# The last stage moved into the expert tiles' block, with a token's two weighted rows side by side in DRAM

## The chip, the cores and the metric

The kernel runs on one core of a Trainium2 chip. The metric is the device time of one execution in microseconds (us). Before the change it was 1156.76 us, the median of 3 runs (1155.6 to 1159.92). The profile counts 16 DMA engines for the core. The program issues transfers from three queues: SP's and ACT's (plain transfers) and POOL's (transfers whose rows are addressed by a table of indices).

## The reference, cut to what matters

The program is a small vision transformer on 64 images. Patches become 37 tokens of 256 numbers for each image; an attention and a ternary feed-forward layer follow, then a second attention, and last a mixture of 16 experts in which each token goes to two:

```python
h = tok(x)                                  # 64 x 37 x 256
h = h + attn0(layernorm(h))
h = h + ternary_ffn(layernorm(h))
h = h + attn1(layernorm(h))
xt = layernorm(h)                           # 2368 tokens
w, idx = top_k(softmax(xt @ Wr + br), 2)    # two experts of 16 for each token
w = w / sum(w)
o = gelu(xt @ W1[e] + b1[e]) @ W2[e] + b2[e]
h = h + xt + w[0] * o[idx[0]] + w[1] * o[idx[1]]
```

The change touches how the last line is put together: the sum of a token's base row `h + xt` and its two weighted expert rows.

## The kernel before, in words

The program has three phases, each written engine by engine. `setup_embed` loads and prepares weights, makes the tokens and stores them in DRAM (`h0`). `tower` runs the layers on blocks of 8 images, 8 x 37 = 296 tokens. A block lies in SBUF as 99 partitions x 3 columns, so 297 places, of which the last is no token. For each block the tower stores the base rows `h + xt` in `base_d` (24 columns x 99 rows x 256) and the normalised rows in `xn_d`. Beside it the routing finds each token's two experts, and writes for each of its two pairs a tag (row to read, row to write, weight) into that expert's buckets in `tags_d`.

`experts` then works through 52 tiles of 128 pairs. POOL gathers the 128 token rows of a tile from `xn_d` (line 1557, four buffers). TensorE turns them and runs the two layers (lines 1608, 1617, 1630), ACT does the Gelu (1655), DVE adds the bias (1751), ACT multiplies each row by its weight (1663), and POOL scatters the 128 rows to `weighted_d` at the rows that the tags give (1575). The first weighted rows of all tokens lie in the first `24 * 99` rows of `weighted_d`, the second ones in the next `24 * 99`. Meanwhile SP loads the experts' weights one transfer after another (1544, 1547), and after them all base rows with one transfer, 99 partitions x 24 runs of 1 KB (1551).

The order of the work is that of the code: every engine has its own list, and waits on semaphores. The last stage is a second block of `experts`. A block begins on every engine only when all five have ended the one before; POOL ends its list by waiting until its scatters have landed. In the last block SP and ACT each load, for each of the 8 blocks of images, 99 partitions x 3 runs of 1 KB (line 1774), DVE adds both to the base rows (1789, 99 x 768 each), and ACT stores the result in two transfers, 99 partitions x 2 runs and 98 partitions x 1 run (1801, 1804), since place 297 isn't stored.

Two details matter further on. The tags' second entry is a table of the host, `tag_rows`, so where a weighted row goes in `weighted_d` is a matter of numbers. And in `setup_embed` SP writes zeros over the 16 places of `weighted_d` that no token fills (line 378), ahead of two loads of image data (line 514).

Of the kernel before, what the change touches and what calls it, by code (L numbers as in the profile page):

```python
# [23 lines left out]
BF16 = mybir.dt.bfloat16  # L24
U32 = mybir.dt.uint32
I32 = mybir.dt.int32
ALU = mybir.AluOpType
# [8 lines left out]
D = 256  # L36
# [6 lines left out]
E, EH = 16, 512  # L43
# [8 lines left out]
J = 3  # L52
# [23 lines left out]
XROWS = COLS * R  # L76
BATCHES = ((0, (ITERS - 1) * CTX * J), ((ITERS - 1) * CTX * J, J), (((ITERS - 1) * CTX + 1) * J, J))
BR = 3 * T


class Bag:
# [64 lines left out]
def build(nc, d, out):  # L146
# [5 lines left out]
    with ExitStack() as ctx:  # L152
        def sb(name, shape, dt=F32):
            return ctx.enter_context(nc.sbuf_tensor(name, shape, dt))
        k = Bag()
        k.ident = sb("ident", [P, P])
        k.ident_bf = sb("ident_bf", [P, P], BF16)
        k.ones = sb("ones", [P, P])
        k.ones_bf = sb("ones_bf", [P, P], BF16)
        r = k.route = Bag()  # L160
        most = max(n for lo, n in BATCHES)
        r.pr, r.pr2, r.ta, r.tb = (sb("route_" + n, [R, most, E]) for n in ("probs", "rest", "a", "b"))
        r.oh = [sb(f"choice{n}", [R, most, E]) for n in range(2)]
        r.both = sb("both", [R, most, E], BF16)
        r.red, r.m1, r.m2, r.top = (sb("route_" + n, [R, most]) for n in ("red", "m1", "m2", "top"))
        r.dest = [sb(f"dest{n}", [R, COLS], U32) for n in range(2)]
        r.tags = sb("tags", [R, COLS, 2, TAG])
        r.rank, r.run = sb("rank", [R, E]), sb("run", [R, E])
        r.upto, r.upto_bf = sb("upto", [R, R]), sb("upto_bf", [R, R], BF16)
        r.valid, r.spare = sb("valid", [R, COLS]), sb("spare", [R, 2, COLS])  # L170
        k.logits = sb("logits", [R, COLS, E])
        k.ps = ctx.enter_context(nc.psum_tensor("ps", [P, 8, 512], F32))
        with ExitStack() as tower_ctx:
            def sbt(name, shape, dt=F32):
                return tower_ctx.enter_context(nc.sbuf_tensor(name, shape, dt))
            k.half = sbt("half", [P, J])
            k.attn = []
            for l in range(2):
                a = Bag()
                a.w = sbt(f"attn_w{l}", [P, 4, 2, D])  # L180
                a.qb, a.kb, a.vb = (sbt(f"attn_{n}b{l}", [P, 2]) for n in "qkv")
                a.ob = sbt(f"attn_ob{l}", [P, D])
                a.bias = sbt(f"score_bias{l}", [BR, 2, HT // 2], BF16)
                a.vbm = sbt(f"attn_vbm{l}", [P, 2, GH])
                k.attn.append(a)
            k.rot = sbt("rot", [P, P])
            k.cos, k.sin = sbt("cos", [P, T]), sbt("sin", [P, T])
            k.head_mask = sbt("head_mask", [P, QH])
            k.value_mask = sbt("value_mask", [GK, H])
            k.feat_mask = sbt("feat_mask", [P, 2, GH])  # L190
            k.ident3 = sbt("ident3", [BR, PR], BF16)
            k.eps3, k.minus3 = sbt("eps3", [P, J]), sbt("minus3", [P, J])
            k.w1 = sbt("w1", [P, 2, FH], BF16)
            k.w2 = sbt("w2", [P, MH, D], BF16)
            k.wunit = sbt("wunit", [P, 2])
            k.conv = sbt("conv", [P, MH, 4])
            k.wr = sbt("wr", [P, 2, E])
            k.br = sbt("br", [P, E])
            phase(nc, setup_embed, d, k, h0, xn_d, tags_d, weighted_d)
            phase(nc, tower, k, h0, base_d, xn_d, tags_d)  # L200
        phase(nc, experts, d, k, base_d, xn_d, tags_d, weighted_d, out)


def route_signals(sem):
# [99 lines left out]

def setup_embed(nc, ctx, sem, d, k, h0, xn_d, tags_d, weighted_d):
    def sb(name, shape, dt=F32):
        return ctx.enter_context(nc.sbuf_tensor(name, shape, dt))

# [57 lines left out]
    def fill_dram(sp):  # L368
# [6 lines left out]
        sp.dma_start(h0[B * T:B * T + P, :], zero[:, :]).then_inc(filled, 16)  # L375
        sp.dma_start(xn_d[XROWS:XROWS + P, :], zero[:, :]).then_inc(filled, 16)
        sp.dma_start(tags_d.rearrange("(a b) n -> a (b n)", b=P), d.tags_init).then_inc(filled, 16)
        sp.dma_start(weighted_d[0:2 * COLS * R, :].rearrange("(a b) n -> a b n", b=J * R)[:, J * R - 1, :],
                     zero[0:2 * NB, :]).then_inc(filled, 16)

    def store_small(sp):

# [126 lines left out]
    with nc.Block() as block:  # L509
        @block.sync  # L510
        def _(sp):
# [27 lines left out]
            body(EITERS - 1, True)  # L539
            for c in cs:  # L540
                sp.wait_ge(c.stored, 16 * stores(c, EITERS))
            sp.wait_ge(filled, 16 * 5)
            sp.wait_ge(split_out, 16 * 3)

        @block.scalar
# [941 lines left out]
def experts(nc, ctx, sem, d, k, base_d, xn_d, tags_d, weighted_d, out):  # L1487
    def sb(name, shape, dt=F32):
# [2 lines left out]
    ew1 = sb("ew1", [P, E, 2, EH])  # L1491
    ew2 = sb("ew2", [P, E, EH // P, D])
    eb2 = sb("eb2_all", [P, E, D])
    base = sb("base", [R, COLS, D])
    tile_b1 = sb("tile_b1", [P, EH // P, TILES])
    tile_expert, tile_loads = sb("tile_expert", [1, TILES], I32), sb("tile_loads", [1, TILES], I32)
    x_rows, to_rows = sb("x_rows", [P, TILES], U32), sb("to_rows", [P, TILES], U32)
    weight = sb("pair_weight", [P, TILES])
    before_base = base[:, :, :].rearrange("p c n -> p (c n)")
    b1_rows, expert_no, tile_no = before_base[0:E, 0:EH], sb("expert_no", [E, 1]), sb("tile_no", [1, TILES])  # L1500
    nt, na, nb_ = sb("n_tiles", [1, E]), sb("tiles_a", [1, E]), sb("tiles_b", [1, E])
    bucket0 = sb("bucket0", [1, E])
    tile_cmp, tile_first = (before_base[0:1, a:a + TILES * E].rearrange("p (t e) -> p t e", e=E)
                            for a in (EH, EH + TILES * E))
    tile_sum, tile_float, tile_row = (sb(n, [1, TILES]) for n in ("tile_sum", "tile_float", "tile_row"))
    tile_is, bucket_of = sb("tile_is", [E, TILES]), sb("bucket_of", [TILES, 1], U32)
    tile_tags = before_base[0:TILES, EH + 2 * TILES * E:EH + 2 * TILES * E + P * TAG]
    ew1_loaded, ew2_loaded, eb_loaded, t_loaded = (sem(n) for n in ("ew1_loaded", "ew2_loaded", "eb_loaded", "t_loaded"))
    base_in = sem("base_in")
    step, experts_known, rows_known, row_turned = (sem(n) for n in ("step", "experts_known", "rows_known", "row_turned"))  # L1510
    row_ready, tile_spread, tile_chosen, tile_b1_mm = (sem(n) for n in ("row_ready", "tile_spread", "tile_chosen",
                                                                        "tile_b1_mm"))
# [2 lines left out]
    sig = route_signals(sem)  # L1515
    k.route.bank = [ps[:, 0, :]]
    lo, n_cols = BATCHES[2]
    tables = [(tile_no[:, :], d.tile_no), (bucket0[:, :], d.bucket_start[0:1, :]), (b1_rows[:, :], d.b1),
              (expert_no[:, :], d.expert_no)]

# [12 lines left out]
    xb = [sb(f"mx{n}", [P, D]) for n in range(XB)]  # L1533
    x_in = [sem(f"x_in{n}") for n in range(XB)]

    with nc.Block() as block:
        @block.sync
        def _(sp):
# [9 lines left out]
                if e == 0:  # L1548
                    sp.dma_start(eb2[:, :, :], d.b2.unsqueeze(0).broadcast_to([P, E, D])).then_inc(eb_loaded, 16)
            sp.wait_ge(tags_ready, 3)  # L1550
            sp.dma_start(base[:, :, :], base_d.rearrange("c r n -> r c n")).then_inc(base_in, 16)
            sp.wait_ge(base_in, 16)

        @block.gpsimd
        def _(g):
# [13 lines left out]
            for i in range(TILES):  # L1569
                c = cs[i % 2]  # L1570
                if i + XB < TILES:
# [2 lines left out]
                g.wait_ge(c.o_ready, i // 2 + 1)  # L1574
                g.indirect_dma_start(weighted_d, bass.IndirectOffsetOnAxis(ap=to_rows[:, i:i + 1], axis=0),  # L1575
                                     c.o[:, :], None).then_inc(c.o_out, 16)
            for c in cs:
                g.wait_ge(c.o_out, 16 * (TILES // 2))

        @block.tensor  # L1580
        def _(t):
# [64 lines left out]
        def _(a):  # L1646
# [20 lines left out]
            for i in range(TILES):  # L1667
                gelu(i)
                if i > 0:
                    weigh(i - 1)  # L1670
            weigh(TILES - 1)

        @block.vector
        def _(v):
# [83 lines left out]
            for i in range(TILES):  # L1758
# [1 line left out]
                    fixed_w1(i + 2)  # L1760
                    turned_x(i + 2)
                add_b2(i)


    taken = ew1[0:R, :, :, :].rearrange("p e f n -> p (e f n)")
    got = [[taken[:, (2 * b + n) * J * D:(2 * b + n + 1) * J * D] for n in range(2)] for b in range(NB)]
    got_in = [sem(f"got_in{b}") for b in range(NB)]
    added, stored = sem("added"), sem("out_stored")
    out_rows = out.rearrange("b t n -> (b t) n")
    last_rows = NT - (J - 1) * R  # L1770
    with nc.Block() as block:
        def load(eng, b, n):
            rows = (n * COLS + J * b) * R
            eng.dma_start(got[b][n].rearrange("p (j n) -> p j n", j=J),  # L1774
                          weighted_d[rows:rows + J * R, :].rearrange("(j p) n -> p j n", p=R)).then_inc(got_in[b], 16)

        @block.sync
        def _(sp):
            for b in range(NB):
                load(sp, b, 0)  # L1780
            sp.wait_ge(stored, 16 * 2 * NB)

        @block.vector
        def _(v):
            for b in range(NB):
                sums = base[:, J * b:J * b + J]
                v.wait_ge(got_in[b], 32)
                for n in range(2):
                    v.tensor_tensor(sums, got[b][n].rearrange("p (j n) -> p j n", j=J), sums, ALU.add)\  # L1789
                        .then_inc(added, 1)  # L1790
                    if n == 0:
                        v.wait_ge(added, 2 * b + 1)

        @block.scalar
        def _(a):
            for b in range(NB):
                load(a, b, 1)
            for b in range(NB):
                a.wait_ge(added, 2 * b + 2)
                start = NT * b  # L1800
                a.dma_start(out_rows[start:start + (J - 1) * R, :].rearrange("(j p) n -> p j n", p=R),
                            base[:, J * b:J * b + J - 1, :]).then_inc(stored, 16)
                start += (J - 1) * R
                a.dma_start(out_rows[start:start + last_rows, :], base[0:last_rows, J * b + J - 1, :])\
                    .then_inc(stored, 16)

def shape_constants():  # L1810
# [43 lines left out]
    rows = (np.arange(COLS)[None, :, None] * R + np.arange(R)[:, None, None]).astype(f)  # L1854
    tag_rows = np.zeros((R, COLS, 2, TAG), f)
    tag_rows[:, :, :, 0] = rows
    tag_rows[:, :, :, 1] = rows + XROWS * np.arange(2)[None, None]
    t["tag_rows"] = tag_rows
    tags = np.zeros((TAGS, TAG), f)
    tags[:, 0] = XROWS  # L1860
# [59 lines left out]
```

## Time and profile before

| | |
|---|---|
| median of 3 runs | 1156.76 us |
| the profiled execution | 1161.45 us |
| its span, first to last instruction | 1159.0 us |
| TensorE busy (matmul) | 818.3 us, 71% of the span |
| DVE, ACT, POOL busy | 690.3, 452.9, 304.3 us |
| setup and embedding | about 0 to 100 us of the span |
| tower | to about 880 us |
| experts' tiles | about 880 to 1117 us |
| last stage | 1128 to 1159 us |

The span is shorter than the execution, which includes what lies before the first and after the last instruction. The engines' busy shares are averages over stages of different kinds: in the tower and the tiles TensorE is busy most of the time, while in the last stage it does nothing, and DVE and the DMA engines do all the work.

### The profile page before, as it was taken

What the parts mean: (1) busy time and instruction counts of PE and PEld (TensorE: products, weight loads), DVE (VectorE), ACT (ScalarE), POOL (GpSimd) and SP (SyncE); (2) the same over time, 40 slices, a digit from 0 to 9 for tenths busy, and PEclk for the clock granted to TensorE, in tenths of its full rate; (3) what the DMA queues carried; (4) which work ended last, traced back from release to release, by engine and by line L of the source; (5) the groups of instructions that cost most, each with busy time, mean ns of one, the idle gap of its engine ahead of it and who ended that gap; (6) DMA issues with size and microseconds to landing.
All of it is one profiled execution on the core that took longest, in us unless ns stands there. A gap on an engine that the chain in (4) does not pass through costs nothing. (4 is left out here: it accounts for less than half of the span.)

```text
span 1159.0 us, 18384 instructions
## 1 busy us (share of the span) xinstructions
PE 818.3 (71%) x6591; PEld 676.5 (58%) x6591; DVE 690.3 (60%) x1526; ACT 452.9 (39%) x1030; POOL 304.3 (26%) x374
## 2 busy tenths in 40 slices
PE   7675587289986389896399887289311599999940
PEld 6564466167765277674277765267210588999940
DVE  3587296967587966677876488867404233333415
ACT  1220244644544654544554544644100243444420
POOL 1443310020500020600020600020673344555510
PEclk9787698589898599998589888589655799999985
DMA  8531000000010000100000100000005886222217
GB/s 286 169 127 32 31 22 1 1 1 2 22 44 1 0 1 2 36 29 2 0 1 2 43 1 2 0 1 1 22 22 169 268 271 194 74 71 72 69 34 250
DMA packets 54773, 68.88 MB, mean 59 GB/s; under 512 B 9570, under 2 KB 46594, under 8 KB 54414
## 3 DMA queue, kind: packets, MB, share of 16 engines
q1 hardware_dynamic: 37468, 46.10, 12.2%
q0 software_dynamic: 6576, 13.79, 4.0%
q10 hardware_dynamic: 10642, 7.83, 2.2%
q8 instruction: 55, 0.90, 0.3%
q14 instruction: 32, 0.26, 0.1%
HBM read 50.69 MB, written 17.36 MB: 59 GB/s over the span
## 5 line engine op out<-in xcount | busy, mean ns | idle before, releaser
L1089 POOL TENSOR_TENSOR t_var<-t_mv,eps 99x3 f32<-99x3 f32 x32 | 6.2, 194 | 556.0 <-DVE t_mv L847 555.6
L1277 PE MATMUL ps<-t_xt,attn_w 128*128 128x296 f32 x384 | 111.1, 442 | 4.6 <-DVE t_region L855 3.5
L1617 PE MATMUL ps<-mxt,mw 128*128 128x128 f32 x832 | 103.8, 279 | 0.0
L1617 PEld LDWEIGHTS ps<-mxt,mw 128*128 128x128 f32 x832 | 99.6, 196 | 0.1
L1630 PE MATMUL ps<-ew,mht 128*128 x416 | 98.3, 380 | 0.8 <-ACT mht L1655 0.8
L1277 PEld LDWEIGHTS ps<-t_xt,attn_w 128*128 128x128 f32 x384 | 76.4, 205 | 32.0 <-issue 6.0
L1155 ACT ACTIVATE t_xh<-t_h,t_shift,t_rstd 99x256 f32<-99x256 f32 x72 | 38.0, 590 | 109.9 <-POOL t_shift L1096 109.9
L1630 PEld LDWEIGHTS ps<-ew,mht 128*128 128x128 f32 x416 | 75.1, 190 | 9.1 <-issue 1.0
L1357 PEld LDWEIGHTS ps<-t_v,t_pt 111*64 111x64 f32 (+1 forms) x1536 | 71.2, 125 | 11.8 <-issue 6.2
L1655 ACT ACTIVATE mht<-ps,tile_b 128x128 f32<-128x128 f32 x208 | 59.3, 369 | 46.7 <-PE ps L1617 46.6
L1357 PE MATMUL ps<-t_v,t_pt 111*64 111x51 f32 (+3 forms) x1536 | 76.9, 214 | 0.6
L1575 POOL DMA_INDIRECT weighted_d<-mo,to_rows x52 | 51.7, 995 | 94.8 <-ACT mo L1663 94.8
L1190 ACT ACTIVATE t_pt<-ps 111x404 f32<-111x404 f32 (+1 forms) x128 | 46.9, 422 | 66.5 <-PE ps L1345 66.5
L1270 PE MATMUL ps<-ident,t_xh 99*128 99x99 f32 x144 | 27.8, 324 | 60.4 <-ACT t_xh L1155 58.5
L1737 DVE COPY mw<-ew 128x1024 f32 x52 | 36.1, 694 | 55.2 <-issue 46.3
L1751 DVE TENSOR_TENSOR mob<-ps,eb_all 128x256 f32<-128x256 f32 x52 | 22.1, 424 | 75.7 <-PE ps L1630 75.7
L577 PE MATMUL ps<-wc,x 128*128 128x257 f32 x216 | 53.4, 409 | 12.0 <-DMA x<-in_x 12.0
L1270 PEld LDWEIGHTS ps<-ident,t_xh 99*128 99x128 f32 x144 | 19.4, 181 | 68.7 <-ACT t_xh L1155 67.9
L885 DVE TENSOR_REDUCE t_mx<-ps 101x16 f32<-101x592 f32 x64 | 49.3, 770 | 16.5 <-PE ps L1332 15.8
L1345 PE MATMUL ps<-ident,t_sc 101*111 101x101 f32 x384 | 51.9, 272 | 9.8 <-DVE t_v L875 7.9
L1178 ACT ACTIVATE t_region<-ps,attn_vbm,feat_mask 128x296 f32<-128x296 f32 x96 | 49.0, 610 | 20.9 <-PE ps L1277 20.9
L1184 ACT ACTIVATE t_sc<-t_sc 101x592 f32<-101x592 f32 x64 | 43.5, 692 | 34.0 <-DVE t_sc L887 33.9
(218 smaller groups left out, 1818.4 us busy)
## 6 DMA issues: line engine op xcount, KB each, us to landing
ew<-in_W SPq DMA_DIRECT2D x32, 512.0 KB, 4.7
x<-in_x SPq DMA_DIRECT2D x6, 1152.0 KB, 8.3
t_h_in<-tokens_d SPq DMA_DIRECT2D x8, 297.0 KB
base_d<-t_qf SPq DMA_DIRECT2D x8, 297.0 KB
xn_d<-t_xh SPq DMA_DIRECT2D x8, 297.0 KB
base<-base_d SPq DMA_DIRECT2D x1, 2376.0 KB
ew<-weighted_d SPq DMA_DIRECT2D x8, 297.0 KB
ew<-weighted_d ACTq DMA_DIRECT2D x8, 297.0 KB
```

The costliest lines, as they stand in the source:

```text
L577: t.matmul(ps[0:P, 4 * c.s + j, 0:D + 1], c.x[:, i, P * j:P * j + P], wc[:, i, :], start=(i == 0), stop=(i == KF - 1))
L885: v.tensor_reduce(mx, scores, AX.X, ALU.max).then_inc(c.sem["row_max"], 1)
L1178: vr = a.activation(c.vr[:, f, :, r, :], c.ps[:, 2 + f, 0:NT].rearrange(images, i=NI), ACT.Identity, bias=k.attn[l].vbm[:, f, r:r + 1], sc ...
L1190: pt = a.activation(c.pt[:, g:g + n, 0:PR], src, ACT.Copy)
L1270: tr = t.transpose(c.ps[:, f, R * j:R * j + R], c.xh2[n % 2][:, j, P * f:P * f + P], k.ident[0:R, 0:R])
L1277: mm = t.matmul(c.ps[:, bank, 0:NT], w[:, which, i, P * f:P * f + P], c.xt[:, i, 0:NT], start=(i == 0), stop=(i == 1))
L1345: tr = t.transpose(c.ps[0:GK, 2 + g // 4, PR * (g % 4):PR * (g % 4 + 1)], c.sc2[0:PR, q % 2, group_col(g):group_col(g) + GK], k.ident[0:PR ...
L1357: mm = t.matmul(c.ps[64 * i:64 * i + m, 3, Y0 + DV * h:Y0 + DV * (h + n)], c.pt[:, g, 64 * i:64 * i + m], c.v[:, 2 * (q % NPAIR) + i, h:h ...
L1575: g.indirect_dma_start(weighted_d, bass.IndirectOffsetOnAxis(ap=to_rows[:, i:i + 1], axis=0), c.o[:, :], None).then_inc(c.o_out, 16)
L1617: mm = t.matmul(c.ps[:, 1, P * m:P * m + P], c.w1[:, f, P * m:P * m + P], c.xt[:, f, :], start=(f == 0), stop=(f == 1))
L1630: mm = t.matmul(c.ps[:, 3, 0:D], c.ht[:, f, :], ew2[:, bass.ds(e, 1), f, :].rearrange("p o n -> p (o n)"), start=(f == 0), stop=(f == EH / ...
L1655: h = a.activation(c.ht[:, m, :], c.ps[:, 1, P * m:P * m + P], ACT.Gelu, bias=tile_b1[:, m, i:i + 1])
```

## The change

The second block of `experts` is gone; what it did stands at the end of the lists of the first. SP and ACT wait there for the scatters (POOL no longer does), SP loads the blocks 0, 2, 4 and 6, ACT the blocks 1, 3, 5 and 7, DVE adds after its last tile, and ACT stores.

The layout of the last stage is another one. `tag_rows` now puts a token's two weighted rows in the rows 2t and 2t + 1 of `weighted_d`. A partition takes four tokens in one run (`RUN = 4`), so that a block of 296 tokens lies on 74 partitions (`LANES = 74`). One load brings 74 partitions x one run of 8 KB, both weighted rows of four tokens, and one store takes 74 partitions x one run of 4 KB. The base rows are loaded accordingly, as 74 partitions x 8 runs of 4 KB. The pad place isn't loaded any more, and the zeros for it in `setup_embed` are gone. The routing's scratch tables move from the part of SBUF that is held throughout to the tower's, with a second, smaller set in `experts`; what is computed with them is the same.

```diff
+RUN = 4
+LANES = NT // RUN
...
-        sp.dma_start(weighted_d[0:2 * COLS * R, :].rearrange("(a b) n -> a b n", b=J * R)[:, J * R - 1, :],
-                     zero[0:2 * NB, :]).then_inc(filled, 16)
...
-    base = sb("base", [R, COLS, D])
+    base = sb("base", [LANES, NB, RUN, D])
...
+    def load_weighted(eng, b):
+        rows = 2 * J * R * b
+        eng.dma_start(both_ways[:, b, :, :, :].rearrange("p r s n -> p (r s n)"),
+                      weighted_d[rows:rows + 2 * NT, :].rearrange("(p m) n -> p (m n)", p=LANES))\
+            .then_inc(got_in[b], 16)
...
-            sp.dma_start(base[:, :, :], base_d.rearrange("c r n -> r c n")).then_inc(base_in, 16)
+            sp.dma_start(base[:, :, :, :], base_d.rearrange("(b c) r n -> b (c r) n", b=NB)[:, 0:NT, :]
+                         .rearrange("b (p r) n -> p b r n", r=RUN)).then_inc(base_in, 16)
             sp.wait_ge(base_in, 16)
+            for c in cs:
+                sp.wait_ge(c.o_out, 16 * (TILES // 2))
+            for b in range(0, NB, 2):
+                load_weighted(sp, b)
+            sp.wait_ge(stored, 16 * NB)
...
-            for c in cs:
-                g.wait_ge(c.o_out, 16 * (TILES // 2))
...
             weigh(TILES - 1)
+            for c in cs:
+                a.wait_ge(c.o_out, 16 * (TILES // 2))
+            for b in range(1, NB, 2):
+                load_weighted(a, b)
+            for b in range(NB):
+                a.wait_ge(added, 2 * b + 2)
+                a.dma_start(out_rows[NT * b:NT * b + NT, :].rearrange("(p r) n -> p r n", r=RUN),
+                            base[:, b, :, :]).then_inc(stored, 16)
...
+            v.wait_ge(base_in, 16)
             for b in range(NB):
-                sums = base[:, J * b:J * b + J]
-                v.wait_ge(got_in[b], 32)
+                v.wait_ge(got_in[b], 16)
                 for n in range(2):
-                    v.tensor_tensor(sums, got[b][n].rearrange("p (j n) -> p j n", j=J), sums, ALU.add)\
+                    v.tensor_tensor(base[:, b, :, :], both_ways[:, b, :, n, :], base[:, b, :, :], ALU.add)\
                         .then_inc(added, 1)
...
-    tag_rows[:, :, :, 1] = rows + XROWS * np.arange(2)[None, None]
+    tag_rows[:, :, :, 1] = 2 * rows + np.arange(2)[None, None]
```

On ACT, the end of the list before; `mht` and `mo` are a tile's hidden and weighted rows, `ew` the SBUF space into which the weighted rows are loaded, `base` the sums:

```order
L1655 ACTIVATE mht<-ps,tile_b 128x128 x4
L1663 ACTIVATE mo<-mob,pair_weight 128x256 x2
L1536 UNCONDITIONAL_BRANCH
L1794 UNCONDITIONAL_BRANCH
L1774 DMA ew<-weighted_d 99x3x256 x8
L1801 DMA out<-base 99x2x256
L1804 DMA out<-base 98x256
```

The last two rows come eight times. And the end of ACT's list now:

```order
L1674 ACTIVATE mht<-ps,tile_b 128x128 x4
L1682 ACTIVATE mo<-mob,pair_weight 128x256 x2
L1547 DMA ew<-weighted_d 74x2048 x4
L1697 DMA out<-base 74x1024 x8
L1551 UNCONDITIONAL_BRANCH
```

The two branches ahead of the loads, from block to block, are gone; eight loads became four and sixteen stores eight, of 74 partitions each. On SP, the end of the list before, from the last weights on:

```order
L1544 DMA ew<-in_W 128x2x512
L1547 DMA ew<-in_W 128x4x256
L1551 DMA base<-base_d 99x24x256
L1536 UNCONDITIONAL_BRANCH
L1777 UNCONDITIONAL_BRANCH
L1774 DMA ew<-weighted_d 99x3x256 x8
L1771 UNCONDITIONAL_BRANCH
```

And the same place now:

```order
L1559 DMA ew<-in_W 128x2x512
L1562 DMA ew<-in_W 128x4x256
L1566 DMA base<-base_d 74x8x1024
L1547 DMA ew<-weighted_d 74x2048 x4
L1551 UNCONDITIONAL_BRANCH
```

The base load keeps its place behind the weights; the loads of the weighted rows follow it without a branch.

## Rows read from the trace of the kernel before

**Rows 1.** Chain of waits from 1100 us on: start, length, what.

```profile
1128.11 0.34 ACTq L1774
...
1134.16 13.74 DMA ew<-weighted_d
```

**Rows 2.** Stretches: PE, PEld, DVE, ACT, POOL busy, then PEclk, DMA share, GB/s.

```profile
1118.00:1120.00 2.00, 0.00 (x0) 0.00 (x0) 0.00 (x0) 0.00 (x0) 0.00 (x0) 0.73 0.00 0
1120.00:1128.00 8.00, 0.00 (x0) 0.00 (x0) 0.00 (x0) 0.00 (x0) 0.00 (x0) 0.50 0.00 0
...
1134.00:1136.00 2.00, 0.00 (x0) 0.00 (x0) 1.19 (x2) 0.00 (x0) 0.00 (x0) 0.50 0.75 264
...
1157.00:1158.00 1.00, 0.00 (x0) 0.00 (x0) 0.00 (x0) 0.00 (x0) 0.00 (x0) 0.50 0.28 96
1158.00:1159.00 1.00, 0.00 (x0) 0.00 (x0) 0.00 (x0) 0.00 (x0) 0.00 (x0) 0.50 0.00 0
```

**Rows 3.** Timeline, last tile to the loads: start, length, engine, work.

```profile
1116.10 0.97 POOL L1575 DMA_INDIRECT weighted_d<-mo,to_rows  x1 [0.76 <-ACT mo L1663]
1128.10 9.14 SPq L1774 DMA_DIRECT2D ew<-weighted_d  x8
```

**Rows 4.** DMA issues from 1116 to 1120 us: last, us from issue to landing.

```profile
weighted_d<-mo,to_rows POOLq DMA_INDIRECT x1, 2.4
```

**Rows 5.** DMA packets from 1128 to 1159 us.

```profile
DMA packets 7496, 7.29 MB, mean 235 GB/s; under 512 B 376, under 2 KB 7496, under 8 KB 7496
```

**Rows 6.** DMA packets from 1128 to 1138 us, loads alone.

```profile
DMA packets 2093, 2.08 MB, mean 208 GB/s; under 512 B 66, under 2 KB 2093, under 8 KB 2093
```

**Rows 7.** DMA from 60.95 to 61.90 us; the queue: packets, MB, share of 16 engines.

```profile
DMA packets 17, 0.02 MB, mean 20 GB/s; under 512 B 1, under 2 KB 17, under 8 KB 17
...
q1 hardware_dynamic: 17, 0.02, 6.8%
...
score_bias<-rel_part SPq DMA_DIRECT2D x1, 42.8 KB
```

**Rows 8.** DMA from 885.5 to 892.5 us.

```profile
DMA packets 715, 2.85 MB, mean 407 GB/s; under 512 B 82, under 2 KB 340, under 8 KB 588
...
q1 hardware_dynamic: 676, 2.84, 99.5%
```

**Rows 9.** GB/s from 940 to 958 us, in 40 slices.

```profile
GB/s 296 96 178 323 309 228 137 178 109 305 387 391 301 225 309 391 398 232 314 328 423 219 207 57 278 348 414 291 125 214 287 364 337 234 200 275 376 423 330 178
```

**Rows 10.** SP's queue, 850 to 1159 us: waits, us in total, times, longest.

```profile
SPq L1536 <- DMA base<-base_d: 16.1, 1, 16.1
```

**Rows 11.** Timeline of PE around the base load.

```profile
957.20 1.89 PE L1630 MATMUL ps<-ew,mht 128*128 x8
...
961.39 1.89 PE L1630 MATMUL ps<-ew,mht 128*128 x8
965.87 0.69 PE L1608 MATMUL ps<-ident,mx 128*128 128x128 f32 x2 [2.58 <-DMA mx<-xn_d,x_rows]
...
969.27 1.89 PE L1630 MATMUL ps<-ew,mht 128*128 x8
...
973.01 1.89 PE L1630 MATMUL ps<-ew,mht 128*128 x8
```

**Rows 12.** Timeline of the setup.

```profile
40.34 0.58 SPq L378 DMA_DIRECT2D weighted_d<-zero  x1
...
40.97 2.82 SPq L514 DMA_DIRECT2D x<-in_x  x2
...
49.74 2.51 PE L577 MATMUL ps<-wc,x 128*128 128x257 f32 x5 [6.36 <-DMA x<-in_x]
```

**Rows 13.** Line 1789: ns min/median/max, first and last start us, forms.

```profile
L1789 DVE TENSOR_TENSOR base<-ew,base x16: 948/958/959, 1133.3 to 1150.8; 99x768 f32<-99x768 f32 x16
```

More of the change, by code:

```diff
@@ L160, in build @@
         r = k.route = Bag()
[L161 to L165, printed above, removed]
         r.dest = [sb(f"dest{n}", [R, COLS], U32) for n in range(2)]
@@ L175, in sbt @@
                 return tower_ctx.enter_context(nc.sbuf_tensor(name, shape, dt))
+            route_space(sbt, k, max(n for lo, n in BATCHES))
             k.half = sbt("half", [P, J])
@@ L198, in build, with route_space @@
             k.br = sbt("br", [P, E])
-            phase(nc, setup_embed, d, k, h0, xn_d, tags_d, weighted_d)
+            phase(nc, setup_embed, d, k, h0, xn_d, tags_d)
             phase(nc, tower, k, h0, base_d, xn_d, tags_d)
         phase(nc, experts, d, k, base_d, xn_d, tags_d, weighted_d, out)
+def route_space(sb, k, most):
+    r = k.route
+    r.pr, r.pr2, r.ta, r.tb = (sb("route_" + n, [R, most, E]) for n in ("probs", "rest", "a", "b"))
+    r.oh = [sb(f"choice{n}", [R, most, E]) for n in range(2)]
+    r.both = sb("both", [R, most, E], BF16)
+    r.red, r.m1, r.m2, r.top = (sb("route_" + n, [R, most]) for n in ("red", "m1", "m2", "top"))
 def route_signals(sem):
@@ L303, in route_gpsimd, with setup_embed @@
                                  r.tags[:, col, i, :], None).then_inc(sig["scattered"], 16)
-def setup_embed(nc, ctx, sem, d, k, h0, xn_d, tags_d, weighted_d):
+def setup_embed(nc, ctx, sem, d, k, h0, xn_d, tags_d):
     def sb(name, shape, dt=F32):
@@ L541, in _ @@
                 sp.wait_ge(c.stored, 16 * stores(c, EITERS))
-            sp.wait_ge(filled, 16 * 5)
+            sp.wait_ge(filled, 16 * 4)
             sp.wait_ge(split_out, 16 * 3)
@@ L1498, in experts @@
     weight = sb("pair_weight", [P, TILES])
-    before_base = base[:, :, :].rearrange("p c n -> p (c n)")
+    before_base = base[:, :, :, :].rearrange("p b r n -> p (b r n)")
     b1_rows, expert_no, tile_no = before_base[0:E, 0:EH], sb("expert_no", [E, 1]), sb("tile_no", [1, TILES])
@@ L1505, in experts @@
     tile_sum, tile_float, tile_row = (sb(n, [1, TILES]) for n in ("tile_sum", "tile_float", "tile_row"))
+    both_ways = ew1[0:LANES, :, :, :].rearrange("p e f n -> p (e f n)").rearrange("p (b r s n) -> p b r s n", b=NB, r=RUN,
+                                                                                s=2)
     tile_is, bucket_of = sb("tile_is", [E, TILES]), sb("bucket_of", [TILES, 1], U32)
@@ L1508, in experts @@
     ew1_loaded, ew2_loaded, eb_loaded, t_loaded = (sem(n) for n in ("ew1_loaded", "ew2_loaded", "eb_loaded", "t_loaded"))
-    base_in = sem("base_in")
+    base_in, added, stored = sem("base_in"), sem("added"), sem("out_stored")
+    got_in = [sem(f"got_in{b}") for b in range(NB)]
+    out_rows = out.rearrange("b t n -> (b t) n")
     step, experts_known, rows_known, row_turned = (sem(n) for n in ("step", "experts_known", "rows_known", "row_turned"))
@@ L1517, in experts @@
     lo, n_cols = BATCHES[2]
+    route_space(lambda name, *form: sb("last_" + name, *form), k, n_cols)
     tables = [(tile_no[:, :], d.tile_no), (bucket0[:, :], d.bucket_start[0:1, :]), (b1_rows[:, :], d.b1),
@@ L1762, in _ @@
                 add_b2(i)
[L1765 to L1778, printed above, removed]
-            for b in range(NB):
[L1780 to L1785, printed above, removed]
-                sums = base[:, J * b:J * b + J]
-                v.wait_ge(got_in[b], 32)
+            v.wait_ge(base_in, 16)
+            for b in range(NB):
+                v.wait_ge(got_in[b], 16)
                 for n in range(2):
-                    v.tensor_tensor(sums, got[b][n].rearrange("p (j n) -> p j n", j=J), sums, ALU.add)\
+                    v.tensor_tensor(base[:, b, :, :], both_ways[:, b, :, n, :], base[:, b, :, :], ALU.add)\
                         .then_inc(added, 1)
@@ L1792, in _ @@
                         v.wait_ge(added, 2 * b + 1)
[L1794 to L1805, printed above, removed]
 def shape_constants():
```

## The prediction

> **What bounds the kernel now.** I read the chain of waits at the end of the span first, then the stretches there, then the DMA packets, and then went back to every other place that the change touches. The chain from 1100 us on is one long transfer: the loads of the weighted rows, the adds and stores behind them [rows 1]. The stretches show why. From 1118 to 1128 us nothing moves: no engine and no DMA is busy. Then the DMA runs at one steady rate, 264 GB/s at a share of 0.75 of its 16 engines, until it falls off between 1157 and 1158, and 1.1 us later the span ends [rows 2]. DVE is idle most of that time. So the tail has two parts, an empty one between two blocks and one bound by the DMA engines in use.
>
> How many engines are in use is the point of this case, and packets tell it. The loads move in runs of 1 KB; what is under 512 B in that stretch can only be the marks by which a DMA engine reports its share of a transfer done. From 1128 to 1138 us there are 66 marks and 2.08 MB, of which one load is 0.304 MB [rows 6]: six loads ended, a seventh under way, so 11 marks for each load of 99 rows. Over the whole tail there are 376 [rows 5]: 24 transfers of 99 rows at 11 are 264, and the 112 left belong to 8 stores of 98 rows, 14 each. Neither uses 16. In the setup, 37 rows are stored (line 388, 1184 B a row): 17 packets in 0.95 us, 1 of them a mark, at 6.8% of the engines, where one engine of 16 is 6.25% [rows 7]. So 99 = 9 x 11 runs on 11 engines, 98 = 7 x 14 on 14, 37 on one. Each time it is the largest divisor of the number of rows, up to 16.
>
> **The change part by part.** *The empty stretch goes.* The last scatter is issued at 1116.10 [rows 3] and lands 2.4 us later [rows 4], at 1118.5; the first load is issued at 1128.10 [rows 3]. SP and ACT now wait for that landing themselves, so the loads start 9.6 us earlier. What waits behind them is only the last stage. POOL has nothing left to do.
>
> *The transfers.* 74 is 2 x 37, and its largest divisor up to 16 is 2. By the pattern each load, each store and the base load run on two DMA engines. Bytes hardly change: 8 x 74 x 8 KB = 4.85 MB in, 8 x 74 x 4 KB = 2.42 MB out, 7.27 MB against 7.29 now [rows 5].
>
> The rate of one engine: now 264 / 11 = 24.0 GB/s with 1 KB runs [rows 2, 6]. With 16 engines full (99.5%) and runs up to 16 KB it is 407 / 16 = 25.4 [rows 8], and the best slice elsewhere gives 423 / 16 = 26.4 [rows 9]. Runs of 8 and 4 KB stand nearer to the second, so I take 25.4, two engines 50.8 GB/s: 7.27 MB take 143.1 us (137.7 at 26.4, 151.5 at 24.0). Now, 7.29 MB at 264 are 27.6 us of the 29.8 from 1128.1 to 1157.9, so 2.2 us go into start and end; I keep these.
>
> The Trainium skill, "DMA: Bandwidth & Descriptors", section "Why a DMA increments its semaphore by 16 and not by 1", states what the three cases suggest: the number of engines is the largest k up to 16 that divides the slowest dimension of both sides; by it 74 rows give 2, and the 143.1 us stand. The trace agrees for 99, 98 and 37 rows; for 74 no row here shows it.
>
> *SP's and ACT's loads share these two engines.* Now the two queues load at once, and the share is 0.75 [rows 2]; two separate sets of 11 wouldn't fit into 16, and a load spread over all 16 would show near 1.0. So both queues start from the same engines, and splitting the loads over two queues buys nothing.
>
> *DVE and the store order.* An add of 99 x 768 takes 958 ns [rows 13]; for 74 x 1024 I scale by 1024 / 768 to 1.28 us, 16 of them 20.4 us, beside 143 us of transfers. I count nothing: while the last block's two adds run (2.6 us), the stores of earlier blocks still queue behind ACT's loads. Without that cover it would be 2.6.
>
> *The base load.* It hides behind the tiles, but not quite: SP waits 16.1 us for it [rows 10], and meanwhile TensorE's second layers start at 957.20, 961.39, 969.27 and 973.01, where the undisturbed step is the last, 3.74 us. That is 0.45 + 4.14 = 4.6 us lost, TensorE waiting for gathered rows once for 2.58 us [rows 11]. So gathers share DMA engines with it, and a gather has landed only when its slowest share has. On two engines the base load takes 2.42 MB / 50.8 = 47.7 us, three times as long, and its packets are 4 KB instead of 1. Bounds: no loss at all, if two slow engines of 16 don't hold a gather up (4.6 us gained), and all 47.7 lost (43 more than now). The nearest row gives 4.6 x 47.7 / 16.1 = 13.6; since one packet of 4 KB ahead of a gather's holds it four times as long, I take 20, 15 more than now. The load still ends near 1020 us, ahead of the tail.
>
> *The setup.* SP no longer issues the zeros, 0.58 us just ahead of two loads of image data, for one of which TensorE waits 6.36 us [rows 12]. I take 0.6 us gained (0 if the loads' own bytes set that time). The routing's other buffers and the interleaved rows change no instruction's size: nothing.
>
> **The sum**, in the profiled execution: 1118.5 + 2.2 + 143.1 + 1.1 (last packet to the end of the span) + 15 - 0.6 = 1279.3 us of span, where it is 1159.0. With the 2.45 us outside the span, 1281.7 against 1161.45, so 120.3 us more. The profiled execution is 4.7 us above the median of the runs, 1156.76; 1156.76 + 120.3 gives **1277 us**.
>
> **The rivals.**
>
> *The transfers spread widely* (the faster side). If long runs are dealt out to many engines whatever the number of rows, then the first term is all that counts: 1118.5 + 2.2 + 7.27 MB at 264 GB/s (27.5) + 1.1 - 0.6 = 1148.7, 1146 on the median; at 407 GB/s, 1137. For it: fewer and larger runs, and 407 GB/s are possible [rows 8]. Against it: 37 rows of one run each, the same form, stayed on one engine [rows 7]. It decides from some 8 engines on: with the 9.6 us gained, 7.27 MB may take 37.2 us, which is 195 GB/s. The Trainium skill, same page, section "Rules for kernel authors", asks for transfers of a MiB or more on 128 partitions, and one load grows from 0.3 to 0.6 MB; by that alone the tail would come out on this side. No run here shows it for 74 rows.
>
> *SP and ACT get different pairs.* Then ACT's pair carries half of the loads and all stores, 2.42 + 2.42 MB, 95.5 us: 47.6 less, 1229 us. Against it is the share of 0.75.
>
> *The base load starves the tiles.* If gathers hardly pass a queue of 4 KB packets, all 47.7 us are lost: 28 more than I take, 1305 us. For it: a gather is one of the few things that TensorE already waits for there [rows 11]. Against: the tiles went on at more than half of their pace.
>
> **How the numbers follow.** Two engines and a base load that slows the tiles: 0.73, with its own range 1252 to 1293 (fast rate and no base loss: 143.1 - 5.4, and 20 less; slow rate and some more loss). Starving 0.13, different pairs 0.06, wide spread 0.06, and 0.02 for what lies between the latter and no change. The range is 1252 to 1314, the upper end with 151.5 us of transfers and the base load's full bound; it leaves out the two last rivals. What a measurement of this kernel can tell from no change is 0.5%, 6 us: faster 0.06, within it 0.01, slower 0.93.
>
> **What would show it.** Right: loads that start near 1119 us plus what the base load cost; about two marks for each load and store, 32 in the tail; a DMA share near 0.13 and some 51 GB/s from there to the end; the wait for the base load near 50 us, with a stretch of slower tiles after 958. Wrong: a tail share above 0.5 (wide spread), 0.25 and 100 GB/s while loads run (different pairs), or even steps of 3.7 us after 958 (no base loss).

## The result and the profile after

The changed kernel takes 1261.7 us (median of 6 runs, 1258.9 to 1262.4) against 1157.9 us before (6 runs): 1.089 times as long, with a 95% interval of 1.087 to 1.091. In what follows "after" is the execution of the changed kernel that was profiled: 1262.37 us, a span of 1260.4 us.

The chain of waits from the last scatter on (start, length, what), which answers to [rows 1, 3, 4]:

```profile
1116.97 2.41 DMA weighted_d<-mo,to_rows
1119.38 0.02 issue
1119.39 0.03 SPq L1570
...
1119.77 48.51 DMA ew<-weighted_d
1168.28 0.02 issue
1168.30 1.23 DVE base L1794
```

The empty stretch is gone: the last scatter lands at 1119.38, and SP issues the first load 0.08 us later, where 12.0 us lay between the scatter's issue and the loads before [rows 3]. But the next link of the chain is the wait for one load, 48.5 us from its issue to its landing, with the other loads on the same DMA engines; before it was 13.7 [rows 1]. The stretches show what the transfers run at (columns as in [rows 2]):

```profile
1121.00:1140.00 19.00, 0.00 (x0) 0.00 (x0) 0.00 (x0) 0.00 (x0) 0.00 (x0) 0.50 0.13 50
1140.00:1213.00 73.00, 0.00 (x0) 0.00 (x0) 14.40 (x12) 0.00 (x0) 0.00 (x0) 0.50 0.13 53
1213.00:1258.50 45.50, 0.00 (x0) 0.00 (x0) 4.80 (x4) 0.00 (x0) 0.00 (x0) 0.50 0.13 53
1258.50:1260.40 1.90, 0.00 (x0) 0.00 (x0) 0.00 (x0) 0.00 (x0) 0.00 (x0) 0.50 0.02 9
```

A share of 0.13 at 50 to 53 GB/s, flat for 137 us, whether loads run alone, loads beside stores, or stores alone. 0.13 of 16 engines is two engines, at some 26 GB/s each. Before, the same bytes had 0.75 and 264 GB/s [rows 2]. The packets say the same (DMA from 1119.4 to 1260 us; the queues' rows: packets, MB, share of 16 engines):

```profile
DMA packets 1216, 7.27 MB, mean 52 GB/s; under 512 B 32, under 2 KB 32, under 8 KB 624
...
q10 hardware_dynamic: 912, 4.85, 8.4%
q1 hardware_dynamic: 304, 2.42, 4.2%
```

1216 packets instead of 7496 [rows 5], and 32 marks: two for each of 8 loads and 8 stores. The packets became fewer and longer, and the DMA engines that carry them became two. The marks are the surer count of engines: before, the share of 0.75 would be 12 of 16 where the marks give 11, and one stretch further down shows a share of 1.06.

DVE's adds take 1220 ns each and wait 83 us in all for loads (line 1794 alone, as [rows 13]; the row under it is idle time of DVE and times):

```profile
L1794 DVE TENSOR_TENSOR base<-ew,base x16: 1212/1220/1222, 1145.5 to 1217.4; 74x1024 f32<-74x1024 f32 x16
...
  DMA ew<-weighted_d: 83.0, 4
```

Where the 101.4 us of span went, by four points of the two timelines:

| Stretch | before, us | after, us | difference |
|---|---|---|---|
| start to the first gathered tile on TensorE | 909.1 | 904.3 | -4.8 |
| from there to the last scatter's issue | 207.0 | 212.7 | +5.6 |
| last scatter's issue to the first load | 12.0 | 2.5 | -9.5 |
| first load to the end of the span | 30.9 | 140.95 | +110.05 |

The last two rows are the change's two halves. The first two are small, and differ from execution to execution, as the runs below show.

### The profile page after: what moved, and what is told of

The parts are those of the page before. It is cut to its first block and busy times, and to the rows that moved or that the text cites. A ratio compares the mean times of both kernels' runs of the same rounds, so it can differ in the third digit from the quotient of the medians.

```text
span 1260.4 us, 18356 instructions
## 1 busy us (share of the span) xinstructions
PE 819.1 (65%) x6591; PEld 673.6 (53%) x6591; DVE 697.6 (55%) x1526; ACT 452.1 (36%) x1030; POOL 305.1 (24%) x374
## 5 line engine op out<-in xcount | busy, mean ns | idle before, releaser
L1361 PEld LDWEIGHTS ps<-t_v,t_pt 111*64 111x64 f32 (+1 forms) x1536 | 71.2, 125 | 11.8 <-issue 6.1
L1794 DVE TENSOR_TENSOR base<-ew,base 74x1024 f32<-74x1024 f32 x16 | 19.2, 1219 | 83.3 <-DMA ew<-weighted_d 83.0
```

The source lines that it names most:

```text
L1361: mm = t.matmul(c.ps[64 * i:64 * i + m, 3, Y0 + DV * h:Y0 + DV * (h + n)], c.pt[:, g, 64 * i:64 * i + m], c.v[:, 2 * (q % NPAIR) + i, h:h ...
```

## The experiments

**The move into the block alone.** The kernel before, with its 99-row layout; only the stage is moved.

```diff
+            for c in cs:
+                sp.wait_ge(c.o_out, 16 * (TILES // 2))
+            for b in range(NB):
+                load(sp, b, 0)
+            sp.wait_ge(stored, 16 * 2 * NB)
...
-            for c in cs:
-                g.wait_ge(c.o_out, 16 * (TILES // 2))
```

> The old layout (99 partitions, 1 KB runs) and the zeros in the setup stay; only the last stage is moved into the tiles' block. If the empty stretch between the blocks is a price of the block change alone, the loads start some 0.1 us after the last scatter has landed, the tail keeps its 30.9 us, and the time falls by 9.6 us, to about 1148 us. Rival: what fills the stretch (fetching the code of the last stage, say) comes back at the same place; then it stays near 1158 us.

1148.68 us (4 runs), a ratio to before of 0.9929 (0.9908 to 0.9951). Its timeline at the end of the tiles:

```profile
1112.67 0.97 POOL L1591 DMA_INDIRECT weighted_d<-mo,to_rows  x1 [0.76 <-ACT mo L1677]
1115.15 2.29 ACTq L1544 DMA_DIRECT2D ew<-weighted_d  x4
1115.16 2.18 SPq L1544 DMA_DIRECT2D ew<-weighted_d  x4
```

2.5 us from the last scatter to the loads, as after, and 30.6 us from the loads to the end, as before (30.9). By the ratio the move is worth 8.2 us (5.7 to 10.7), and the loss lies in the 74 rows.

**Pieces of 64 and 10 rows, pieces of 37 rows.** The changed kernel, with loads and stores cut by rows; the first also cuts the base load.

```diff
+CUTS = ((0, 64), (64, LANES))           # first kernel; the second: ((0, 37), (37, 74))
...
-        eng.dma_start(both_ways[:, b, :, :, :].rearrange("p r s n -> p (r s n)"),
+        for p0, p1 in CUTS:
+            eng.dma_start(both_ways[p0:p1, b, :, :, :].rearrange("p r s n -> p (r s n)"),
```

> The changed kernel, with every load, store and the base load cut into 64 and 10 partitions, so that the same runs of 8 and 4 KB go in transfers of 64 and 10 rows. If the number of engines is the largest divisor of the rows up to 16, 64 rows take 16 engines and 10 rows 10: an engine has at most 5 runs of a load's 74, 0.49 MB in the tail instead of 3.64, 19 us at 26 GB/s instead of 139; marks rise from 2 to 26 for each block's load and for its store, 416 in the tail. Time about 1140 us (1134 to 1148). Rival: the long runs, or two weighted rows side by side, are what is slow; then the tail stays near 140 us and the time near 1262.

> The changed kernel, with every load and store of the last stage cut into two of 37 partitions; the base load is left at 74. If 37 rows go to one engine, and to the same one each time, 7.27 MB pass through one engine at 26 GB/s: 279 us instead of 139, about 1400 us in all, at a DMA share near 0.065 and 26 GB/s. Rival: a transfer's engines are dealt in turn, or by the partitions, so that the two halves run on two engines: about 1262 us, as the changed kernel. A second rival, that more and smaller transfers spread better: below 1262.

Pieces of 37 rows: 1396.3 us (one run). All of them share one engine; a stretch of its tail:

```profile
1200.00:1300.00 100.00, 0.00 (x0) 0.00 (x0) 9.60 (x8) 0.00 (x0) 0.00 (x0) 0.50 0.06 26
```

0.06 is 1/16. Twice as many transfers in flight, on two queues, and half the rate: what counts is the divisor, and every transfer starts from the same engine.

Pieces of 64 and 10 rows: 1160.02 us (10 runs), ratio 1.0015 (1.0003 to 1.0026). The loss is gone but the forecast gain did not come. DMA over its tail, and a stretch in it:

```profile
DMA packets 1600, 7.28 MB, mean 189 GB/s; under 512 B 416, under 2 KB 416, under 8 KB 1008
```

```profile
1124.00:1128.00 4.00, 0.00 (x0) 0.00 (x0) 0.00 (x0) 0.00 (x0) 0.00 (x0) 0.50 1.00 188
```

416 marks are 16 pairs of 16 + 10: the number of engines came out as expected. All 16 engines are busy (1.00), and yet carry 188 GB/s, 11.8 each instead of 26. A busy share of 1.00 is no proof of a full rate. Something other than the number of engines limited these transfers: long runs in DRAM, or the 64 neighbouring partitions on the chip's side.

**Which of the two: shorter runs, or spread partitions.** Both start from the pieces of 64 and 10 rows. One loads 1 KB at a time, the other puts the 64 rows on every second partition (0 to 126), the 10 on odd ones; its base load also fills the odd partitions that hold no token, which lies ahead of the tail.

```diff
+            for s in range(2):                                   # 1 KB runs
+                eng.dma_start(both_ways[p0:p1, b, :, s, :], ...[p0:p1, :, s, :])
```

```diff
+CUTS = ((0, 64, 0, 2), (64, LANES, 1, 2))                        # every second partition
...
+            eng.dma_start(both_ways[q0:q0 + q * (p1 - p0):q, b, :, :, :].rearrange("p r s n -> p (r s n)"),
```

> The kernel with transfers of 64 and 10 rows on partitions 0 to 73, but each load is cut in two, the first and the second rows of the tokens, so that a partition takes 4 runs of 1 KB from each instead of one of 8 KB. If it is the partitions that hold the loads at 190 GB/s, they stay there: a tail of 36 to 42 us. Rival: long runs collide in DRAM; then runs of 1 KB bring at least the 264 GB/s of the kernel before, and a tail of 30 us or less.

> The kernel with transfers of 64 and 10 rows (it had a tail of 38 us at 190 GB/s with all engines busy), with the 64 rows on the even partitions 0 to 126 and the 10 on odd ones, instead of on partitions 0 to 73. Rows, runs and addresses in DRAM are the same. DVE adds on 128 partitions, and the base load also fills the odd partitions that hold no token, so its tile stage is a few us slower; the tail is what is looked at. If 64 neighbouring partitions are reached through half of SBUF's ways in, the spread partitions use all of them: loads at 350 to 400 GB/s, a tail of 20 to 25 us. Rival: reading long runs from DRAM with 16 engines at once is what is slow: 190 GB/s and 37 us again.

DMA over the tail with 1 KB runs (1164.51 us, one run), in 40 slices:

```profile
GB/s 0 43 293 193 193 193 193 145 98 171 197 191 192 190 207 121 185 199 197 198 191 210 123 193 231 269 280 143 206 90 295 271 254 270 226 214 8 210 89 0
```

Still mostly 190 to 199 GB/s while the loads run (slices 4 to 24, with dips down to 98; stores join from the 13th on). On every second partition (1150.19 us, one run):

```profile
1124.00:1128.00 4.00, 0.00 (x0) 0.00 (x0) 3.16 (x3) 0.00 (x0) 0.00 (x0) 0.50 0.97 309
1128.00:1132.00 4.00, 0.00 (x0) 0.00 (x0) 3.93 (x5) 0.00 (x0) 0.00 (x0) 0.50 1.06 322
```

The same bytes, rows, runs and engines, and 309 to 322 GB/s instead of 188. So it is where the rows lie on the partitions. Each of these two kernels ran once; 309 against 188 is a gap far above what executions differ by. The Trainium skill, "SBUF — State Buffer", section "Door 1: The DMA port swizzle (why `[64,N]` ≈ `[32,N]`)", states the reason: partitions 0 to 63 reach 8 of 16 ports, with 196 GB/s measured for a transfer of 1 MiB. The trace agrees, with 188; by the bits that the page says choose the port, the even partitions reach all 16, and the rows above show them faster.

**Full width, two ways.** Each image's tokens are halved, one half on partitions 0 to 63, the other on 64 to 127. The first kernel loads the halves apart, SP the lower, ACT the upper; the second loads 128 rows at once, and cuts the base load into 32 pieces that follow one another. The lines are from the second kernel:

```diff
-                      weighted_d[rows:rows + 2 * NT, :].rearrange("(p m) n -> p (m n)", p=LANES))\
...
+    lanes_d = weighted_d[0:P * 2 * HALVES[0][1], :].rearrange("(p m) n -> p (m n)", p=P)
...
+            eng.dma_start(both_ways[0:lanes, t0:t1, :, :].rearrange("p r s n -> p (r s n)"),
+                          lanes_d[0:lanes, 2 * D * t0:2 * D * t1]).then_inc(got_in[b], 16)
...
+                        sp.dma_start(base[B * h + NI * b:B * h + NI * b + NI, t0:t1, :], rows[:, at + t0:at + t1, :])
...
+                        sp.wait_ge(base_in, 16 * pieces)
```

> The changed kernel with another layout of the last stage: an image on each of 64 partitions, tokens 0 to 18 on partitions 0 to 63 and tokens 19 to 36 on 64 to 127, four chunks of 4 or 5 tokens. Every load and store has 64 rows, with runs of 6 to 10 KB and 3 to 5 KB; the base load is 16 transfers of 8 rows. If 64 rows take 16 engines, 7.27 MB move at 380 to 410 GB/s, 18 to 19 us, with 2 us of start and 1 us of end a tail of some 22 us from the last scatter's landing: about 1139 us (1134 to 1146). If the rows side by side are slow by themselves, over 1160.

> The layout with an image's 37 tokens on two partitions, but with 128 rows in one load: the weighted rows lie in DRAM in the order of the partitions (38 rows for each), so four loads of 128 rows with runs of 8 to 10 KB, and one of 64 rows with 2 KB; stores of 64 rows as in the run before. The base load is 32 transfers of 8 rows, one after another, so that little of it stands ahead of a gather. If partitions set the rate, 128 of them in one transfer bring 350 to 400 GB/s for the loads (they had 250), a tail of 21 to 24 us, and with a tile stage as in the kernel before a time of 1138 to 1143 us. If DRAM holds long runs back, loads stay at 250 GB/s and the time near 1147.

The second kernel differs in two things, the width of a load and the pieces of the base load; the tail shows the one, the tiles the other. Halves apart: 1152.89 us (7 runs), ratio 0.9947 (0.9921 to 0.9973). It missed 1139 by two terms. Its tail took 29.7 us instead of 22, at a mean of 244 GB/s, two transfers of 64 neighbouring partitions side by side; and while its base load ran, 16 transfers issued at once with runs of up to 19 KB, TensorE once waited 10.2 us for a gather. TensorE's waits for gathered rows in the tiles (total, times, longest), this kernel first, 128 rows at once second:

```profile
PE ps L1645 <- DMA mx<-xn_d,x_rows: 19.9, 7, 10.2
```

```profile
PE ps L1655 <- DMA mx<-xn_d,x_rows: 7.9, 6, 5.5
```

128 rows at once: 1137.23 us (6 runs), ratio 0.9825 (0.9797 to 0.9853), the fastest kernel of this case, 20.6 us below before. After the start of its base load TensorE waits 0.2 us for a gather; whether the shorter runs or the one-after-another order spares it the long wait, these two kernels don't tell. Its stretches while loads run:

```profile
1114.00:1118.00 4.00, 0.00 (x0) 0.00 (x0) 0.94 (x1) 0.00 (x0) 0.00 (x0) 0.50 1.00 425
1118.00:1122.00 4.00, 0.00 (x0) 0.00 (x0) 3.93 (x4) 0.00 (x0) 0.00 (x0) 0.50 1.01 417
```

The same share of 1.00 as with 64 rows, and 2.3 times the rate. Its tail is 25.2 us from the first load (1108.8) to the end of the span, where 21 to 24 were expected.

**The zero rows.** The changed kernel with the setup's 16 zero rows kept.

```diff
+        sp.dma_start(weighted_d[0:2 * COLS * R, :].rearrange("(a b) n -> a b n", b=J * R)[:, J * R - 1, :],
+                     zero[0:2 * NB, :]).then_inc(filled, 16)
```

> The changed kernel with the 16 rows of zeros written in the setup as before (16 rows that the scatters write over later). If their issue of 0.58 us on SP stands on the path, the time rises by 0.6 us over the changed kernel's 1261.7, and by up to 2.9 us if the whole difference at the end of the tower in the two traces came from it. Rival: nothing measurable, as starts of the tiles differ by some 3 us between executions anyway: 1260 to 1263.

1261.62 us (6 runs), ratio to before 1.0892 (1.0863 to 1.092), against 1261.7 without them: nothing that a measurement can tell.

**The base load.** The term of the forecast that was furthest off. Once it reads 1 KB runs in four transfers of 74 rows (two engines still), once it is two transfers of 37 rows (one engine).

```diff
+            for r in range(RUN):
+                sp.dma_start(base[:, :, r, :], ....rearrange("b (p r) n -> p b r n", r=RUN)[:, :, r, :])
```

```diff
+BASE_CUTS = ((0, LANES // 2), (LANES // 2, LANES))
...
+                sp.dma_start(base[p0:p1, :, :, :], ....rearrange("b (p r) n -> p b r n", r=RUN)[p0:p1])
```

> The changed kernel, with its base load cut into four transfers of 74 rows that read one 1 KB run per partition and group instead of 4 KB runs; everything else as changed. It still sits on 2 DMA engines and moves the same 2.42 MB, but in 2368 packets of 1 KB (four times the packets of 4 KB). The question is the term of the forecast that was mis-sized: the losses that the gathers of token rows take while this load runs (8.3 us after, 4.6 before, 20 forecast). Theory A, the gathers queue behind single long packets on these two engines: the longest wait of TensorE for mx falls from 2.5 to about 1 us and the sum of its losses to 4 to 5 us; the tail is unchanged, time 1258 (1255 to 1262). Theory B, what counts is how long two engines are kept busy, whatever the packets: the losses stay at 8 to 9 us, time 1262 (1260 to 1266). Rival, more packets take longer (1 KB packets come at less than 26 GB/s of an engine): the load takes over 55 us, and the losses rise above 10 us, time 1264 or more.

> The changed kernel, with its base load cut into two transfers of 37 rows: each is on one DMA engine, by the run with 37-row loads on the same one, so that the load lasts about 2.42 MB / 26.2 GB/s = 92 us, from 954 to about 1046. Tail unchanged. Theory B (what counts is how long an engine is kept busy): the losses of TensorE's waits for gathered rows run on for 92 us instead of 48 and double, from 8.3 to about 16, time 1269 (1266 to 1274). Rival C (what counts is how many of the 16 engines, hence rows of each gather, the load holds): with one engine instead of two half of the rows of a gather are delayed, but a gather ends with its last row, so the longest wait is unchanged and only the time is longer: the same as B; if the two engines' delays add up instead, the loss per microsecond halves and the sum stays at 8 us, time 1262 (1260 to 1265).

1258.28 and 1265.86 us, one run each; after itself ranges over 3.4 us, so times alone tell little, and the answer is read from TensorE's waits while the load runs. The timeline of PE after, which answers to [rows 11]:

```profile
953.17 1.89 PE L1649 MATMUL ps<-ew,mht 128*128 x8
...
957.08 1.89 PE L1649 MATMUL ps<-ew,mht 128*128 x8
...
961.49 0.44 PE L1627 MATMUL ps<-ident,mx 128*128 128x128 f32 x2 [2.52 <-DMA mx<-xn_d,x_rows]
...
975.55 0.44 PE L1627 MATMUL ps<-ident,mx 128*128 128x128 f32 x2 [0.99 <-DMA mx<-xn_d,x_rows]
...
988.01 0.44 PE L1627 MATMUL ps<-ident,mx 128*128 128x128 f32 x2 [1.01 <-DMA mx<-xn_d,x_rows]
...
1000.61 0.44 PE L1627 MATMUL ps<-ident,mx 128*128 128x128 f32 x2 [1.15 <-DMA mx<-xn_d,x_rows]
```

One long wait as the load begins (2.52 us; before 2.58), and then about 1 us every 12.3 to 14.1 us until it ends. With 1 KB runs:

```profile
963.29 0.44 PE L1628 MATMUL ps<-ident,mx 128*128 128x128 f32 x2 [0.69 <-DMA mx<-xn_d,x_rows]
...
975.67 0.44 PE L1628 MATMUL ps<-ident,mx 128*128 128x128 f32 x2 [0.72 <-DMA mx<-xn_d,x_rows]
```

On one engine:

```profile
961.07 0.44 PE L1631 MATMUL ps<-ident,mx 128*128 128x128 f32 x2 [1.42 <-DMA mx<-xn_d,x_rows]
...
973.44 0.44 PE L1631 MATMUL ps<-ident,mx 128*128 128x128 f32 x2 [0.95 <-DMA mx<-xn_d,x_rows]
...
1072.77 0.44 PE L1631 MATMUL ps<-ident,mx 128*128 128x128 f32 x2 [0.91 <-DMA mx<-xn_d,x_rows]
```

And in the kernel with pieces of 37 rows, whose base load is that of the changed kernel, 74 rows with 4 KB runs:

```profile
959.50 0.44 PE L1631 MATMUL ps<-ident,mx 128*128 128x128 f32 x2 [0.96 <-DMA mx<-xn_d,x_rows]
...
971.90 0.44 PE L1631 MATMUL ps<-ident,mx 128*128 128x128 f32 x2 [0.71 <-DMA mx<-xn_d,x_rows]
...
996.87 0.44 PE L1631 MATMUL ps<-ident,mx 128*128 128x128 f32 x2 [0.76 <-DMA mx<-xn_d,x_rows]
```

The packets of SP's queue end between 1014 and 1018 us after, between 1018 and 1022 with 1 KB runs, and between 1070 and 1075 on one engine. The waits from 955 us on sum to 6.5 us after (5 waits), 5.6 in the run with the zero rows kept (5) and 3.9 with pieces of 37 rows (6), all three with the same base load; to 4.0 with 1 KB runs (6) and to 10.1 on one engine (10). The 4.6 and 8.3 us of the expectations are counted in TensorE's steps and not in these waits.

Leave out the first wait of each run, and two of about 0.2 us. Then one engine held or two makes no difference to a single wait: 0.90 to 1.07 us on one, 0.62 to 1.15 on two. It only sets how long the waits go on. Nor do shorter packets show an effect: 0.69 to 0.91 us with 1 KB runs lies within what 4 KB runs give from one execution to the next. So theory B holds for the steady waits, as far as single traces tell, and theory A isn't shown at all. Neither explains the first wait: 2.5, 1.7 and 1.0 us in the three traces with the same load, 1.4 on one engine, 0.7 with 1 KB runs. What sets that one stays open.

## Why the prediction was right and wrong

*Right, and the bulk of it: two engines.* 74 rows ran on two engines, shown by 32 marks, a share of 0.13 and 53 GB/s, and the pieces of 37 and 64 rows ran on one and sixteen, as the divisor has it. That SP and ACT start from the same engines held as well: "different pairs" would have shown 0.25 while loads run. The wide spread fell with the same rows: each load grew from 0.3 to 0.6 MB, and the rate fell fivefold, from 264 to 53 GB/s. The Trainium skill, "DMA: Bandwidth & Descriptors", section "Why a DMA increments its semaphore by 16 and not by 1", has the rule of the largest divisor; the trace now agrees for 74 and 64 rows too. The Trainium skill, same page, section "Rules for kernel authors", wants a MiB or more on 128 partitions; the one kernel here that loaded 128 rows at once ran at 425 GB/s and agrees.

*Right: the empty stretch.* 9.5 us gained between the profiled executions, against 9.6; the move by itself gave 8.2 us (5.7 to 10.7).

*Mis-sized: the rate of an engine.* I took 25.4 GB/s, from a stretch with all 16 busy; two engines gave 53 / 2 = 26.5 in the steady stretches. First load to end measured 140.95 us, where the sum had 2.2 + 143.1 + 1.1 = 146.4: 5.4 us too much.

*Wrong: the base load.* The sum had 15 us for it beyond what it cost before. The whole tile stage, 207.0 us before and 205.6 with the move alone, took 212.7 after, 210.05 with the zero rows kept (906.8 to 1116.85) and 208.4 with pieces of 37 rows (905.1 to 1113.55): 1.4 to 7.1 us more. The failed step is "4.6 x 47.7 / 16.1 = 13.6", and the raise to 20 for longer packets. The first scaled with the load's duration a loss that had mostly come once: of the 2.82 us that TensorE waited before, 2.58 came at one place, soon after the load began [rows 11]. After, 2.52 us came there again, and what recurred was about 1 us every 12.3 to 14.1 us, 4.0 us in all. The raise has no support: 4 KB and 1 KB runs gave steady waits of one size. The load itself took 62 us (954.2 to about 1016), not 47.7: its first 4 us lie beside the last weights, and from 970 to 1000 us its queue moved 41 GB/s, where the two engines alone gave 53. That the gathers took the rest of these two engines is likely, but no row shows it. "Starving" was not near.

*Not confirmed: the setup.* The 0.6 us for the zero rows can't be seen. That TensorE met the first gathered tile 4.8 us earlier after can't be put down to them: with the zero rows written it did so at 909.1 (before), 907.1 (the move alone) and 906.8 us (zero rows kept), without them anywhere from 903.6 to 908.0 in nine traces. So traces with one and the same setup differ there by over 4 us, and the one of before was the latest of all.

*The DVE adds* took 1.22 us, not 1.28, and hid as foreseen: after the last of them (1217.4 + 1.2) the stores still ran for 40 us.

Together: 5.4 (rate) + 9.4 (base load) + 4.2 (start) - 0.1 (empty stretch) = 18.9 us, by which 120.3 us of forecast difference exceed the 101.4 measured between the profiled executions. The misses that count all fell on one side, and none covered another; the 4.2 of the start lie within what traces with one setup differ by.

*My own expectation of the fix missed as well.* 64 rows on 16 engines were to give 1140 us and gave 1160. The number of engines was right again, but I had read 407 GB/s [rows 8] as the rate of 16 busy engines whatever the partitions.

## What to carry to other kernels

Before changing the shape of a transfer, take its number of rows (the slowest dimension) and find its largest divisor up to 16: that is how many DMA engines it gets, with SP's and ACT's queues starting from the same ones, so a reshape from 99 rows of 1 KB to 74 of 8 KB can cost a factor of five. Then see which partitions it covers: 128 rows at once ran at 425 GB/s, pieces of 64 and 10 neighbouring rows at 188 with every engine busy, so read GB/s beside the DMA share. The marks under 512 B in a quiet stretch, divided by the transfers in it, give the number of engines at once.

## What the runs showed of the hardware

- A DMA share near 1.00 stands for 188 GB/s on partitions 0 to 73 in pieces of 64 and 10, for 309 to 322 with the same pieces spread over 128 partitions, and for 417 to 425 with 128 rows at once. Why the spread ones stay below the 128 is open: adds and stores ran beside them in those stretches, and in slices of 0.75 us they swing between about 200 and 426 GB/s. Whether the pieces of 10 rows make the low slices wasn't tested.
- 1 KB and 8 KB runs were alike at the lowest of these (mostly 190 to 199 against 188 GB/s), so run length was not what the loads of this tail needed.
- While a transfer held one or two engines of 16 for 60 to 120 us, TensorE waited 0.6 to 1.2 us for a gather of 128 rows every 12 to 14 us, alike for one engine and two, and for runs of 1 KB and 4 KB.
